# Pairwise products of a recommendation tower: two samples per matmul in two column groups

**Trace summary.** One profiled execution on the slowest core, in us unless ns is written; L12 is line 12 of the kernel. 1 busy time (PEld: TensorE's weight loads), 2 busy tenths in 40 slices (PEclk: granted clock), 3 DMA queues, 4 the chain that ended last, 5 costly groups with the idle time before them and its releaser, 6 DMA issues.

```text
span 423.3 us, 14289 instructions
## 1 busy us (share of the span) xinstructions
PE 348.2 (82%) x6297; PEld 332.6 (79%) x6297; DVE 253.1 (60%) x790; ACT 133.8 (32%) x235; POOL 251.6 (59%) x260
## 2 busy tenths in 40 slices
PE   1588649998699967998699977998599977997777
PEld 1587549987599857997599867997499866997776
DVE  4789946974099443983379642983469641990201
ACT  2436432323233321432223331433224231332221
POOL 5777777777777773777737773677737773300000
PEclk9859977998589996999589996999889996998989
DMA  7996625513264323613154223523154232502620
GB/s 200 244 239 182 180 67 107 146 53 95 62 126 123 91 59 62 149 60 95 54 93 124 73 80 57 132 80 99 55 79 137 64 89 54 107 2 41 194 42 12
DMA packets 45746, 42.42 MB, mean 100 GB/s; under 512 B 31823, under 2 KB 37301, under 8 KB 45686
## 3 DMA queue, kind: packets, MB, share of 16 engines
q1 hardware_dynamic: 36142, 24.57, 24.8%
q0 software_dynamic: 8192, 16.79, 14.5%
q10 hardware_dynamic: 1352, 0.17, 0.2%
HBM read 35.85 MB, written 5.65 MB: 98 GB/s over the span
## 4 chain that ended last, share of the span: by engine, by line
PE 70%; issue 11%; DVE 10%; ACT 3%; POOL 3%; DMA 2%; ACTq 0%
PE ps_o L343 33%; PE ps_m L380 15%; PE ps_g L368 13%; DVE onehot L711 6%; PE ps_t L352 5%; POOL rows L322 3%; DMA rows<-tables,idx 2%; PE ps_m L407 2%; DVE h_lo L739 1%; ACT h L599 1%; PE ps_o L428 1%; DVE tbl_lo L700 1%; DVE h_hi L737 1%; ACT h L592 1%; PE ps_o L442 1%
## 5 line engine op out<-in xcount | busy, mean ns | idle before, releaser
L322 POOL DMA_INDIRECT rows<-tables,idx x256 | 251.4, 982 | 116.3 <-issue 76.2
L711 DVE TENSOR_SCALAR onehot<-oh_ids,rownum 125x256 fp32r<-125x256 int16 x640 | 195.8, 379 | 68.7 <-PE ps_o L343 68.5
L343 PE MATMUL ps_o<-onehot,tbl_hi 125*128 125x256 f32 x640 | 177.4, 311 | 16.1 <-DVE onehot L711 15.9
L343 PE MATMUL ps_o<-onehot,tbl_lo 125*128 125x256 f32 x640 | 171.0, 301 | 0.5 <-issue 0.5
L343 PEld LDWEIGHTS ps_o<-onehot,tbl_hi 125*128 125x128 f32 x640 | 135.3, 211 | 20.3 <-issue 11.5
L343 PEld LDWEIGHTS ps_o<-onehot,tbl_lo 125*128 125x128 f32 x640 | 135.4, 212 | 0.0
L368 PE MATMUL ps_g<-emb 128*27 128x27 f32 x4096 | 57.3, 206 | 41.4 <-issue 36.6
L368 PEld LDWEIGHTS ps_g<-emb 128*27 128x27 f32 x4096 | 49.6, 117 | 48.6 <-issue 44.9
L553 ACT ACTIVATE emb<-ps_o 128x512 f32<-128x512 f32 x40 | 32.8, 819 | 125.9 <-PE ps_o L343 125.9
L570 ACT ACTIVATE emb<-ps_t 128x512 f32<-128x512 f32 x64 | 49.8, 797 | 14.3 <-PE ps_t L352 14.2
L352 PE MATMUL ps_t<-ident,rows 128*128 128x128 f32 x256 | 38.9, 280 | 8.4 <-DMA rows<-tables,idx 8.4
(11 more groups left out here) (61 smaller groups left out, 214.9 us busy)
## 6 DMA issues: line engine op xcount, KB each, us to landing
oh_ids<-onehot_ids SPq DMA_DIRECT2D x16, 320.0 KB
rows<-tables,idx POOLq DMA_INDIRECT x256
interaction_scratch<-inter SPq DMA_DIRECT2D x28, 91.0 KB
x<-interaction_scratch SPq DMA_DIRECT2D x21, 117.0 KB
interaction_scratch<-inter SPq DMA_DIRECT2D x28, 81.2 KB
inter<-small_tables SPq DMA_DIRECT2D x4, 448.0 KB
x<-small_tables SPq DMA_DIRECT2D x3, 448.0 KB
h<-small_tables SPq DMA_DIRECT2D x3, 448.0 KB
```

The source lines that it names most:

```text
L322: pool.indirect_dma_start(rows[:, G % RING, k, :], None, tables[field], bass.IndirectOffsetOnAxis(ap=idx[:, 4 * G + k:4 * G + k + 1], axis=0),
L343: mm = pe.matmul(o, tbl[p][:, k, PCH * q + c, :], onehot[:, part % PARTS, c, :], start=(q + c + p == 0), stop=(q == 1 and c == PCH - 1 and ...
L711: op = nc.vector.tensor_scalar(onehot[:, part % PARTS, c, :], ids, rownum[0:TPART, PCH * q + c:PCH * q + c + 1], None, ALU.is_equal)
```

**Timings so far.**

| what | value |
|---|---|
| median of 3 runs | 425.11 us (424.81 to 430.86) |
| profiled execution: its own time, its span | 425.45 us, 423.3 us |
| granted TensorE clock, mean | 0.891 |
| TensorE matmul busy | 348.2 us, 82%, 6297 records |
| VectorE, ScalarE, GpSimd busy | 60%, 32%, 59% |
| instruction queue of TensorE | 49 packets, 0.80 MB |

**Task.**

```python
combined = concat([dense[:, None, :], embeddings], axis=1)        # (2048, 27, 128)
interactions = einsum('bfd,bgd->bfg', combined, combined)         # a Gram matrix per sample
z = concat([dense, interactions[:, iu, ju], dense], axis=1)       # iu, ju: the upper triangle
h = maximum(z @ W_top1 + b_top1, 0)                               # 512
h = maximum(h @ W_top2 + b_top2, 0)                               # 256
y = h @ W_top3
```

**Change tried.** A matmul now multiplies the 54 columns of two neighbouring samples with themselves, in two column groups of 64: the two 27x27 blocks on its diagonal are the Grams, the other two blocks are not used. A bank holds 32 samples a column group pair, so a block has eight banks and eight copies, each of the whole bank. The wrapped columns are no longer copied; instead twelve stores (three pieces for each of four places) write them into the scratch. Order of the samples on the host follows. The last half block's stores and loads are spread over the queues of SyncE, ScalarE and GpSimd; the ring of row buffers has six slots; the last dense weights are added from the split ones that are on the chip.

```diff
-    RING = 7
+    RING = 6
-    QUADS, QROWS = 4, 32
-    BANKS = 4
-    BANK_ROWS = 16
+    GROUP_COLS, TWINS = 64, 2
+    QUADS = 4
+    BANKS = 8
+    BANK_PAIRS = 8
+    TWIN_COLS = TWINS * FEATURES
-    BANDS = [(f, min(f + SHIFTS + 1, FEATURES)) for f in (0, SHIFTS + 1)]
+    PIECES = [(0, SHIFTS + 1, 1, FEATURES, 1), (SHIFTS + 1, FEATURES, SHIFTS + 2, FEATURES, SHIFTS + 2),
+              (SHIFTS + 1, FEATURES, 0, SHIFTS, FEATURES)]
+    PIECE_BAND = (0, 1, 1)
+    BAND_PIECES = (1, 2)
...
-        inter = sb("inter", [128, WRAP, TB])
+        inter = sb("inter", [128, TWINS, FEATURES, TB])
...
# turn_interactions
-                sp.wait_ge(gram_copied, 2 * BANKS * (i + 1))
-                for b, (f0, f1) in enumerate(BANDS):
-                    for j in range(QUADS):
-                        g0, g1 = f0 + 1, f1 + SHIFTS
-                        sp.dma_start(scratch[f0:f1, g0:g1, j, :],
-                                     inter[QROWS * j + f0:QROWS * j + f1, g0:g1, :]
-                                     ).then_inc(inter_stored[b], 16)
+                sp.wait_ge(gram_copied, BANKS * (i + 1))
+                for b, (f0, f1, g0, g1, to) in enumerate(PIECES):
+                    for s in range(QUADS):
+                        j, a = s // TWINS, s % TWINS
+                        p = GROUP_COLS * j + FEATURES * a
+                        sp.dma_start(scratch[f0:f1, to:to + g1 - g0, s, :],
+                                     inter[p + f0:p + f1, a, g0:g1, :]
+                                     ).then_inc(inter_stored[PIECE_BAND[b]], 16)
...
# grams
-                    wait(pe, gram_copied, 2 * (BANKS * i + q - 1))
-                    for u in range(BANK_ROWS):
-                        for j in range(QUADS):
-                            a = (HALF * (q // 2) + QROWS * j + BANK_ROWS * (q % 2) + u) * FEATURES
+                    wait(pe, gram_copied, BANKS * i + q - 1)
+                    for u in range(BANK_PAIRS):
+                        for j in range(2):
+                            e = TWIN_COLS * (2 * BANK_PAIRS * q + BANK_PAIRS * j + u)
+                            pair = emb[:, e:e + TWIN_COLS]
                             mm = pe.matmul(
-                                ps_g[q % 2][QROWS * j:QROWS * j + FEATURES, FEATURES * u:FEATURES * (u + 1)],
-                                emb[:, a:a + FEATURES], emb[:, a:a + FEATURES],
-                                start=True, stop=True, tile_position=(0, QROWS * j))
+                                ps_g[q % 2][GROUP_COLS * j:GROUP_COLS * j + TWIN_COLS,
+                                            TWIN_COLS * u:TWIN_COLS * (u + 1)],
+                                pair, pair, start=True, stop=True, tile_position=(0, GROUP_COLS * j))
...
# copy_grams
-                    src = ps_g[q % 2][:, 0:BANK_ROWS * FEATURES].rearrange("p (t g) -> p g t", g=FEATURES)
-                    t = BANK_ROWS * q
-                    nc.scalar.activation(inter[:, 0:FEATURES, t:t + BANK_ROWS], src, ACT.Copy
+                    src = ps_g[q % 2][:, 0:BANK_PAIRS * TWIN_COLS].rearrange(
+                        "p (u a g) -> p a g u", a=TWINS, g=FEATURES)
+                    nc.scalar.activation(inter[:, :, :, BANK_PAIRS * q:BANK_PAIRS * (q + 1)], src, ACT.Copy
                                          ).then_inc(gram_copied, 1)
-                    nc.scalar.activation(inter[:, FEATURES:WRAP, t:t + BANK_ROWS], src[:, 0:SHIFTS, :],
-                                         ACT.Copy).then_inc(gram_copied, 1)
...
# the last half block: SyncE, then GpSimd, then ScalarE
-            store_last(sp, 1, 0, range(QUADS))
-            for c in range(PAIR_CHUNKS):
-                load_last_x(sp, 1, c)
+            store_last(sp, 1, [(0, s) for s in range(QUADS)])
+            load_last_x(sp, 1, 0)
...
+            store_last(pool, 1, [(2, s) for s in range(QUADS)])
+            load_last_x(pool, 1, 2)
...
-            store_last(act, 1, 1, range(QUADS))
+            store_last(act, 1, [(1, s) for s in range(QUADS)])
+            load_last_x(act, 1, 1)
...
# VectorE, ahead of the last layers
-            dve.wait_ge(w_last_loaded, 16 * 5)
-            nc.vector.tensor_tensor(w1_last[:, PAIR_CHUNKS, :], w1_last[:, PAIR_CHUNKS, :], w1_second,
-                                    ALU.add).then_inc(w_last_ready, 1)
+            dve.wait_ge(gram_copied, BANKS * LAST + BANKS // 2)
+            nc.vector.tensor_tensor(w1_last[:, PAIR_CHUNKS, :], w1r[0][:, PAIR_CHUNKS, :].bitcast(f32),
+                                    w1r[1][:, PAIR_CHUNKS, :].bitcast(f32), ALU.add
+                                    ).then_inc(w_last_ready, 1)
```

More of the change, by code:

```diff
@@ L87, in build_tower @@
         ylast = sb("ylast", [1, BLOCK])
-        inter_flat = inter[:, :, :].rearrange("p g t -> p (g t)")
+        inter_flat = inter[:, :, :, :].rearrange("p a g t -> p (a g t)")
         stage = [x[:, :, :].rearrange("p c b -> p (c b)"), h1[:, :, :].rearrange("p c b -> p (c b)"),
@@ L96, in build_tower @@
         w2_last = emb[:, XCHUNKS * N1:XCHUNKS * N1 + K1 * N2].rearrange("p (c n) -> p c n", n=N2)
-        SPARE = (GROUPS * LAST + 1) % RING
-        w1_second = rows[:, SPARE, :, :].rearrange("p k d -> p (k d)")
         def pb(name):
@@ L137, in build_tower @@
         gram_copied = sem("gram_copied")
-        inter_stored = [sem(f"inter_stored{b}") for b in range(len(BANDS))]
-        last_stored = [[sem(f"last_stored{h}_{b}") for b in range(len(BANDS))] for h in range(2)]
+        inter_stored = [sem(f"inter_stored{b}") for b in range(2)]
+        last_piece_stored = [sem(f"last_piece_stored{b}") for b in range(3)]
+        last_stored = [sem(f"last_stored{b}") for b in range(2)]
         x_loaded = [sem(f"x_loaded{c}") for c in range(XCHUNKS)]
@@ L189, in split_of, with store_last @@
             return (N1 if n in (NO + 1, DENSE_ITEM) else 1024, *parts)
-        def store_last(eng, h, b, quads):
-            f0, f1 = BANDS[b]
-            g0, g1 = f0 + 1, f1 + SHIFTS
[L194 to L198, removed]
-        def load_last_x(eng, h, c):
-            b = (PAIR_F * (c + 1) - 1) // BANDS[0][1]
-            for k in range(b + 1):
-                eng.wait_ge(last_stored[h][k], 16 * QUADS)
+        def store_last(eng, h, pieces):
+            for b, s in pieces:
+                f0, f1, g0, g1, to = PIECES[b]
+                j, a = s // TWINS, s % TWINS
+                p, e = GROUP_COLS * j + FEATURES * a, HALF * h + TB // 2 * s
+                eng.dma_start(last_scratch[f0:f1, to:to + g1 - g0, e:e + TB // 2],
+                              inter[p + f0:p + f1, a, g0:g1, TB // 2 * h:TB // 2 * (h + 1)]
+                              ).then_inc(last_piece_stored[b] if h else last_stored[PIECE_BAND[b]], 16)
+        def load_last_x(eng, h, c):
+            for b in ((0,), (0, 1, 2), (1, 2))[c]:
+                if h == 1:
+                    eng.wait_ge(last_piece_stored[b], 16 * QUADS)
+                elif b < 2:
+                    eng.wait_ge(last_stored[b], 16 * QUADS * BAND_PIECES[b])
             src = bass.AP(tensor=last_scratch.tensor,
@@ L242, in turn_interactions @@
                 sp.dma_start(x[:, PAIR_CHUNKS, :], dense_x[i]).then_inc(x_loaded[PAIR_CHUNKS], 16)
-                sp.wait_ge(gram_copied, 2 * BANKS * (i + 1))
-                for b, (f0, f1) in enumerate(BANDS):
-                    for j in range(QUADS):
-                        g0, g1 = f0 + 1, f1 + SHIFTS
-                        sp.dma_start(scratch[f0:f1, g0:g1, j, :],
-                                     inter[QROWS * j + f0:QROWS * j + f1, g0:g1, :]
-                                     ).then_inc(inter_stored[b], 16)
+                sp.wait_ge(gram_copied, BANKS * (i + 1))
+                for b, (f0, f1, g0, g1, to) in enumerate(PIECES):
+                    for s in range(QUADS):
+                        j, a = s // TWINS, s % TWINS
+                        p = GROUP_COLS * j + FEATURES * a
+                        sp.dma_start(scratch[f0:f1, to:to + g1 - g0, s, :],
+                                     inter[p + f0:p + f1, a, g0:g1, :]
+                                     ).then_inc(inter_stored[PIECE_BAND[b]], 16)
                 for c in range(PAIR_CHUNKS):
-                    b = (PAIR_F * (c + 1) - 1) // BANDS[0][1]
-                    sp.wait_ge(inter_stored[b], 16 * QUADS * (i + 1))
+                    b = min(c, 1)
+                    sp.wait_ge(inter_stored[b], 16 * QUADS * BAND_PIECES[b] * (i + 1))
                     src = bass.AP(tensor=scratch.tensor,
@@ L285, in _ @@
             sp.dma_start(x[:, PAIR_CHUNKS, :], dense_x[LAST]).then_inc(x_loaded[PAIR_CHUNKS], 16)
[L286 to L289, removed]
+            sp.wait_ge(gram_copied, BANKS * LAST + BANKS // 2)
+            store_last(sp, 0, [(b, s) for b in range(len(PIECES)) for s in range(QUADS)])
             sp.dma_start(w1_last[0:112, 0:PAIR_CHUNKS, :], w1_pairs[0:112]).then_inc(w_last_loaded, 16)
@@ L292, in _ @@
```

(69 more changed lines are left out.)

**Predicted.** The prediction took TensorE to bound the kernel where the change acts; 37 us from the Grams plus some 4 us of clock, less 6 us of penalties, gave 35 us and a time of 390 us, range 374 to 412 us.

**After the run.** New time over old: 0.900, so faster.

| | before | after |
|---|---|---|
| median | 424.96 us (423.60 to 430.86, 4 runs) | 382.09 us (379.76 to 384.26, 4 runs) |
| ratio, 95% interval | | 0.900 (0.892 to 0.908) |
| profiled execution: its time, span | 425.45 us, 423.3 us | 384.26 us, 381.9 us |
| mean granted clock | 0.891 | 0.969 |
| TensorE matmul records | 6297 | 4249 |

From the page after: the clock in 40 slices, the shares of the chain, and the two groups that answer to the earlier trace rows.

What follows compares the result with a forecast made beforehand.

Steps and rivals of the forecast that it cites:

- Waiting on "issue" read as waiting for instructions: TensorE in the Grams: standing 0.86, 1.90 and 1.55 us before three of four bursts was read as waiting for its instructions.
- 54 columns in two overlapping groups, 24 ns a record, 6 to 7.2 us a block: Gram matmuls: 54 columns take some 47 ns, 24 if groups overlap; two bursts take 6 us, 7.2 at the old refill.
- The strongest way to the other side, no overlap, 12 us a block and 426 us: Grams: without overlap a record takes 47 ns, 256 take 12 us, nothing gained, about 426 us; within 2% had 0.09.
- 4.6 us a block from the Grams, 37 us over eight blocks: Grams: about 11.8 us a block would fall to 7.2 us, leaving a gain of 4.6 us, 37 us over eight.
- Four microseconds of clock: TensorE's clock: fewer gaps should keep it up, some 4 us; layer 1 took 5.45 us where full clock gives 3.6.
- Six microseconds of penalty from gathers, stores and copies: 6 us off: GpSimd's gathers with one slot fewer, twelve stores ahead of x loads, eight copies keeping pace with two banks.

**Why the prediction was right, and which of its terms were mis-sized.**

The time fell from 424.96 to 382.09 us; forecast were 390 us and a range of 374 to 412 us. **Main cause: TensorE no longer waits for its own instructions in the Grams.** Before, a block's Grams (the products of each sample's 27 columns with themselves) were 512 matmul records, two for each sample, and as many weight loads, 1024 instructions; they were dispatched in bursts of 128 records within 1.7 to 2.1 us, and the next burst came 3.45 to 3.75 us after the start of the last. The waits between, which the profile puts down to "issue", were 36.6 us over the run and are 0.5 us after the change. The trace's DMA records and two runs carry this. Of the 25 waits before, 23 are longer than 0.7 us, and each of these ends 1.3 to 1.6 us after a packet of TensorE's instruction queue landed, each after another packet. With one sample per matmul again and everything else as changed, the kernel took 429.72 us (1.008 of before) and the waits were back at 37.2 us. With one tiny matmul more for each of those, which streams a single column, it took 546.55 us, and the bursts stayed at 128 records with starts 3.5 to 4.0 us apart in the block looked at.

- *Waiting on "issue" read as waiting for instructions*: right. The queue's packets fell from 49 to 33 as the records fell from 6297 to 4249, and a packet is 0.80 MB/49 = 16 KB, so 256 instructions at two for each record: 2 x 6297/256 = 49. The Trainium skill, "Runtime: NRT & Kernel Launch", section "Instruction fetch mechanics", has refills of 16 KiB blocks of 256 instructions. The trace agrees with its packets. The same section of the Trainium skill takes fetching to be hidden because dispatch is slower than the fill. Here the measurement decides otherwise: 256 instructions left in 1.8 us, and the next 256 began 3.45 to 3.75 us after these had begun.
- *54 columns in two overlapping groups, 24 ns a record, 6 to 7.2 us a block*: right for every block but the first. It is 26 ns and 6.74 to 7.07 us, and no wait on issue is left inside a block's Grams, since 128 records now last 3.4 us. That is no ample margin, as refills came 3.45 to 3.75 us apart before: in the kernel with one load moved from ScalarE's queue to SyncE's, the Grams of one block did wait 0.32 us on issue ahead of their last two records, until 1.3 us after a packet landed.
- *The strongest way to the other side, no overlap, 12 us a block and 426 us*: it did not happen, and its price was right. With both matmuls in one column group a block's Grams took 12.93 us and the kernel 428.73 us, with the waits on issue gone all the same. So the gain needs both: half the instructions, and columns that go through in parallel. That both matmuls then also write one place was not tried apart. The Trainium skill, "TensorEngine Tiling (Array Packing)", section "Key Properties", says that different tiles can load weights and multiply in parallel. The 26 ns against 50.5 ns agree.
- *4.6 us a block from the Grams, 37 us over eight blocks*: about right in sum, and not evenly spread. All Grams together fell from 97.1 to 62.7 us, by 34.4 us. In the five blocks behind the first they fell from 12.4 to 6.9 us in the mean, by 5.6 us, more than the 4.6 us. The first block gained nothing, 13.4 us before and 14.5 us after: its Grams wait 5.0 us for ScalarE's copies, which begin at 57.7 us before and at 58.7 us after because ScalarE is still splitting weights.
- *Four microseconds of clock*: the mis-sized term. The stretches between the Grams, where the lookups and layers run, fell from 257.2 to 244.3 us, by 12.9 us. Before, TensorE was busy in them for 32 us at the lower clock, after for none; the waits of a middle block's stretch are as long as before, 1.3 to 1.5 us, and 0.5 us of the 12.9 us are one wait on issue that is gone. That the rest is the clock follows from the run with both matmuls in one column group: its Grams were about as long as before, but without waits and from the second block on at the full clock, and its stretches between the Grams took 242.7 us. The mean granted clock of the run rose from 0.891 to 0.969.
- *Six microseconds of penalty from gathers, stores and copies*: the size came out by luck, with 1.3 us at the start and 4.6 us at the end (0.2 and 0.7 us in another profiled run of the same kernel), and not where it was looked for. From 95 to 360 us TensorE waited for no gathered row, though GpSimd's waits for a free slot fell from 37.5 to 2.9 us: the slack of the gathers is used up. It did not wait for a copy in the middle blocks either.
- *The end was not in the sum*: the stretch behind the last Gram grew from 17.9 to 22.5 us in the profiled runs. The load of x on ScalarE's queue stood ahead of the relu and waited for the stores of three queues; with that one load on SyncE the kernel took 376.14 us beside 380.62 us for the changed kernel on the same chip, and the relu of the last block's first half began 3.95 instead of 6.36 us after its layer 1 began. The profiled runs of these two are 3.7 us apart, and 2.4 us of that lie in this step. In the changed kernel's profiled run TensorE also fell to the lower clock behind this wait (0.50 from 366 to 375 us), in its repeated run it did not, and the stretch was 18.6 us, so that part is not in every execution.

So the forecast gain of 35 us came out at 43 us, 41.4 us between the two spans: 34.4 us from the Grams and 12.9 us between them, less 5.9 us at the start and the end. The main term had the right mechanism and nearly the right sum, the penalty had the right size in this run by luck, and the clock gave three times what was put down for it.

**What to carry to other kernels.**

Waits on "issue" between equal bursts of matmuls can be waits for instructions: set the instructions of one packet, here 128 matmul records with their weight loads, against the spacing of refills that the trace shows, and make the matmuls of one packet last about as long. Here 26 ns a record against refills 3.45 to 3.75 us apart was just enough. A larger matmul pays only as far as its columns still go through in parallel, so work out its streaming time beside the wait that it removes. A load that waits for other queues' stores does not belong on the queue of an engine that has critical work behind it.

**What the runs showed of the hardware that was not expected.**

- The pace of small matmuls was not set by the clock alone. Before, one burst of 128 records took 1.82 us at the full clock and a later one of 122 in the same block 1.69 us at the lower one, 14 ns a record both times. Over that run bursts went from 9.4 ns a record (204 in 1.92 us, in the last block, at the full clock) to 16.4 ns (128 in 2.10 us, in the second block, at the lower one).
- Before, at most 237 records went in a block's Grams ahead of the first wait on issue. With their weight loads these are 474 instructions, less than two packets of 256. Some 36 us of slower matmuls ahead of the third block's Grams gave no larger head start: 230 records.
- A quiet stretch shows single refills in the DMA's own figures: 8 GB/s in some windows of 2 us, 0 in others, 16 KB at a time.
- A matmul of one column by one column can cost as much as one of 27 by 27: 256 more of them a block (512 records and as many weight loads) brought 117/8 = 15 us a block, more than the 12.4 us that a middle block's Grams took in all before. They are as many instructions.
